# Perceiver block: another opening for the cross-attention, norm rows from PSUM, router by sort and replace

**Profile.** The page is one execution under the profiler, slowest core; times in us unless marked ns, Lnnn a source line. Parts: engine busy times, 40 slices in busy tenths (PEclk is TensorE's granted clock), DMA queues, the critical chain, the costliest instruction groups (busy, mean ns, idle before and its releaser), DMA issues.

```text
span 132.0 us, 2454 instructions; the slowest of 8 cores (122.3 to 132.0 us)
## 1 busy us (share of the span) xinstructions
PE 108.9 (82%) x958; PEld 98.1 (74%) x958; DVE 65.6 (50%) x168; ACT 61.2 (46%) x131; POOL 78.5 (59%) x69
## 2 busy tenths in 40 slices
PE   5894079920999999999989729889899899999992
PEld 5793078910977888888878619759797899999991
DVE  1500507119665959596311880963888633333331
ACT  3200005320153677777496103795373677775430
POOL 5100033699354079796049970589990399999910
PEclk9999757997569999999999995999999999999999
DMA  2999889999998000063019999500000182000001
GB/s 63 218 111 234 241 142 116 296 283 347 361 422 348 17 0 0 5 226 131 5 53 338 307 430 422 243 5 5 0 0 0 25 332 79 5 0 0 0 2 40
DMA packets 5819, 19.31 MB, mean 146 GB/s; under 512 B 1072, under 2 KB 2992, under 8 KB 4144
## 3 DMA queue, kind: packets, MB, share of 16 engines
q1 hardware_dynamic: 5808, 19.17, 47.0%
HBM read 19.03 MB, written 0.13 MB: 145 GB/s over the span
## 4 chain that ended last, share of the span: by engine, by line
PE 55%; DVE 19%; SPq 14%; DMA 7%; issue 2%; ACT 1%; DVEq 0%
DMA ct<-in_ctxT 7%; PE ps L960 7%; PE ps L904 6%; PE ps L906 5%; PE ps L905 5%; SPq L374 4%; SPq L372 4%; PE ps L1152 3%; PE ps L1158 3%; PE ps L1153 3%; PE ps L968 3%; PE ps L1012 3%; PE ps L1063 3%; DVE xn L672 3%; PE ps L1025 3%; PE ps L1076 3%
## 5 line engine op out<-in xcount | busy, mean ns | idle before, releaser
L457 POOL TENSOR_TENSOR fw_l<-fw_raw,fw_h 128x768 fp32r<-128x768 f32 (+2 forms) x30 | 50.1, 1712 | 12.2 <-ACT fw_h L482 12.2
L482 ACT ACTIVATE fw_h<-fw_raw 128x768 fp32r<-128x768 f32 (+2 forms) x30 | 21.9, 790 | 0.0
L960 PE MATMUL ps<-ct_h,qu_h 128*128 128x258 f32 x32 | 9.8, 324 | 6.1 <-DVE qb_left L711 6.1
L428 POOL TENSOR_TENSOR ct_h<-ct,zero 128x516 fp32r<-128x516 f32 x4 | 4.2, 1047 | 18.0 <-DMA ct<-in_ctxT 14.7
L912 PE MATMUL ps<-ident 128*128 128x128 f32 x82 | 13.4, 321 | 1.6 <-POOL ident L409 1.6
L912 PEld LDWEIGHTS ps<-ident 128*128 128x128 f32 x82 | 12.7, 234 | 2.2 <-POOL ident L409 1.6
L1152 PE MATMUL ps<-fw_h,x_h 128*128 128x384 f32 (+1 forms) x38 | 13.4, 354 | 0.2 <-ACT x_h L482 0.2
L520 ACT ACTIVATE ps<-ps,mx 128x257 f32<-128x257 f32 x16 | 7.1, 444 | 13.2 <-DVE mx L736 13.2
L877 DVE TENSOR_TENSOR hT_l<-ps,hT_h 128x384 fp32r<-128x384 f32 (+1 forms) x10 | 5.3, 529 | 15.8 <-ACT hT_h L482 15.8
L1153 PE MATMUL ps<-fw_l,x_h 128*128 128x384 f32 (+1 forms) x38 | 12.7, 334 | 0.0
L960 PEld LDWEIGHTS ps<-ct_h,qu_h 128*128 128x128 f32 x32 | 6.9, 216 | 6.5 <-DVE qb_left L711 6.4
(11 more groups left out here) (146 smaller groups left out, 257.7 us busy)
## 6 DMA issues: line engine op xcount, KB each, us to landing
fw_raw<-in_ffn SPq DMA_DIRECT2D x9, 1152.0 KB, 10.6
ct<-in_ctxT SPq DMA_DIRECT2D x4, 258.0 KB, 13.3
wq<-in_wqT SPq DMA_DIRECT2D x2, 512.0 KB, 6.2
wk<-in_wk SPq DMA_DIRECT2D x1, 1024.0 KB, 12.3
cn<-in_ctx SPq DMA_DIRECT2D x4, 256.0 KB, 10.0
wv<-in_wvT SPq DMA_DIRECT2D x1, 1024.0 KB, 12.7
wo<-in_woT SPq DMA_DIRECT2D x1, 1024.0 KB, 14.5
lw<-in_lwT SPq DMA_DIRECT2D x1, 1024.0 KB, 16.0
```

The lines of the kernel that those rows point to most:

```text
L428: nc.gpsimd.tensor_tensor(hi, raw, zero[:, 0:1, None].broadcast_to(list(raw.shape)), ALU.add).then_inc(done, 1)
L457: nc.gpsimd.tensor_tensor(fw_l[s][:, w], fw_raw[s][:, w], f32(fw_h[s][:, w]), ALU.subtract).then_inc(fw_low, 1)
L482: return nc.scalar.activation(dst, src, ACT.Identity)
L960: mm(ps[:, t, 0:NKP], qu_h[:, kc, b, t * P:(t + 1) * P], c[b % 2][:, kc, :], start=kc == 0 and c is ct_h, stop=False)
```

**Timings so far.**

- time, median of 3: 131.47 us
- profiled execution, slowest core (6): its span: 132.0 us
- spans of the 8 cores: 122.3 to 132.0 us
- busy: PE, DVE, ACT, POOL: 108.9, 65.6, 61.2, 78.5 us
- granted TensorE clock, mean of core 6: 0.935 of full
- granted clock in 0-10, 10-20, 20-30, 30-40 us: 1.00, 0.73, 0.93, 0.66
- PE busy in the same four stretches: 7.96, 3.82, 7.06, 6.48 us
- HBM read: 19.03 MB

**Task.**

```python
# x (32, 32, 256), ctx (32, 257, 256), all fp32
x = x + xattn(layernorm(x), ctx)       # 16 heads of 64; softmax over 257 keys; biases bq, bk, bv, bo
x = x + linear_attn(layernorm(x))      # 16 heads of 16, causal, phi = softplus + 1e-6
x = x + moe(layernorm(x))              # 8 experts of 352, top 2, and a shared expert of 704

def moe(x):
    scores = softmax(x @ gate_w.T)
    topk_w, topk_i = top_k(scores, 2)
    topk_w = topk_w / (topk_w.sum(-1) + 1e-20) * 2.5
    combine = zeros.at[arange(T), topk_i].set(topk_w)
    g = silu(x @ w_gate) * (x @ w_up)              # per expert
    y = einsum('te,etd->td', combine, g @ w_down)
    return y + swiglu(x, sw_gate, sw_up, sw_down)  # shared expert
```

**Change tried.** The loads that spread one row over all partitions (bo, and the last context row of each batch) go: the last rows of the four batches are loaded as 4 rows on ACT's queue and spread by a matmul with a selection matrix, and bo enters the output bank by a matmul with one row. wq is one load of whole rows, wk two; contexts follow in another order, and biases, gate and small loads stand nearer to their use. The folds use eight banks instead of four. Batch 0's scores are made from unsplit fp32 operands, and softmax steps of batch 0 are interleaved with the folds of the second half. The last-key copies, the key bias and the split of the gate go to POOL. The second norm reads its rows in PSUM, and they are kept afterwards. The router's rank by comparisons becomes a sort (`max`) and `match_replace`.

```diff
-HIGH_AT = (((0, 0),), ((0, 1),), ((0, 2),), ())
+HIGH_AT = ((), ((0, 0),), ((0, 1), (0, 2)), ((1, 0), (1, 1)))
-WARM = {"start": 9, "probs": 4, "norm": 10, ...}
+WARM = {"start": 4, "norm": 8, ...}
-        FOLD_BANK = ((4, 5), (6, 7))
+        FOLD_BANK = (((4, 5), (6, 7)), ((1, 2), (3, 0)))
 # loads (sync)
-            for i in range(2):
-                w = slice(i * H * DK // 2, (i + 1) * H * DK // 2)
-                sp.dma_start(wq[:, :, w], a["wqT"][:, :, w]).then_inc(wq_ld[i], 16)
-            ...
-            sp.dma_start(bo_sb[:], a["bo"].partition_broadcast(P)).then_inc(ld["bias"], 16)
-            sp.dma_start(gate[:], a["gateT"]).then_inc(ld["bias"], 16)
-            sp.dma_start(wk[:], a["wk"]).then_inc(ld["wk"], 16)
-            for b in range(NB):
-                sp.dma_start(ct[:, b], ...)
-                sp.dma_start(cn[:, b], ...)
-                sp.dma_start(cn_last[:, b], a["ctx"][b, NK - 1].partition_broadcast(P)).then_inc(cn_ld[b], 16)
+            sp.dma_start(wq[:], a["wqT"]).then_inc(ld["wq"], 16)
+            sp.dma_start(bq_sb[:], a["bq"]).then_inc(ld["bq"], 16)
+            for i in range(2):
+                w = slice(4 * i, 4 * i + 4)
+                sp.dma_start(wk[:, w], a["wk"][:, w]).then_inc(wk_ld[i], 16)
+            sp.dma_start(bk_sb[:], a["bk"]).then_inc(ld["bk"], 16)
+            load_ct(0)
+            load_ct(1)
+            load_cn(0)
+            load_ct(2)
+            ...
 # GpSimd
+            def keep_last(b):
+                pool.wait_ge(ct_ld[b], 16)
+                nc.gpsimd.tensor_copy(c_last[:, b, :], ct[:, b, :, NK - 1]).then_inc(c_last_ready, 1)
+            keep_last(0)
+            split_ct(1)
+            pool.wait_ge(last_copied, 2)
+            split_cn(0)
+            split_ct(2)
+            split_cn(1)
+            ...
 # ScalarE
+            act.dma_start(last_rows[:], a["ctx"][:, NK - 1, :]).then_inc(ld["last"], 16)
+            def fold_copies(g, dt):
+                act.wait_ge(qu_made, KC * g + dt + 1)
+                for odd in range(2):
+                    copy(folded_first(dt, g, odd), made_fold(g, dt, odd)[:, :, 0]).then_inc(qu0_ready, 1)
+                for odd in range(2):
+                    copy(folded(qu_h, dt, g, odd), made_fold(g, dt, odd)[:, :, 1:]).then_inc(qu_high, 1)
+            fold_copies(0, 0)
+            fold_copies(0, 1)
+            fold_copies(1, 0)
+            exp(0, 0)
+            exp(0, 1)
+            fold_copies(1, 1)
+            exp(0, 2)
+            exp(0, 3)
 # VectorE
-                if g == 0:
-                    ...
-                    for b in range(NB):
-                        dve.wait_ge(ct_ld[b], 16)
-                    V.tensor_copy(c_last[:], ct[:, :, :, NK - 1]).then_inc(c_last_ready, 1)
-                    V.tensor_tensor(x_bo[:], x[:], bo_sb[:], ALU.add).then_inc(x_bo_ready, 1)
+            query_bias()
+            maximum(0, 0)
+            fold_low(1, 0, 0)
+            maximum(0, 1)
+            fold_low(1, 0, 1)
+            normalize(0, 0)
+            normalize(0, 1)
+            ...
-            layernorm(1, ps[:, O_BANK, 0:D], x2[:])
+            layernorm(1, ps[:, O_BANK, 0:D])
+            V.tensor_copy(x2[:], ps[:, O_BANK, 0:D]).then_inc(rows_kept, 1)
 # router
-                st.link(V.tensor_reduce(rsm[:, 1:2], rl[:, 1, :], AX.X, ALU.add))
-                ...
-                st.add(V.tensor_tensor(rgt[:, 0], of_f, of_e, ALU.is_gt))
-                st.link(V.tensor_tensor(req[:, 0], of_f, of_e, ALU.is_equal))
-                ...
-                st.link(V.tensor_reduce(rank[:], rgt[:, 1], AX.X, ALU.add))
+                st.add(V.max(top8[:, 0, :], rl[:, 1, :]))
+                ...
+                st.add(V.match_replace(rl[:, 2, :], top8[:, 1, :], rl[:, 1, :], 0.0))
+                ...
+                st.link(V.tensor_scalar(comb[:], rl[:, 3, :], rsm[:, 5:6], None, ALU.mult))
             hidden(0)
-            share()
             hidden(1)
 # TensorE
+            for i in range(2):
+                for b in (2 * i, 2 * i + 1):
+                    ins = mm(ps[:, LAST_BANK[i], (b - 2 * i) * D:(b - 2 * i + 1) * D], sel4[:, b, :], last_rows[:],
+                             start=True, stop=True)
+            def scores_first(t):
+                ...
+                for kc in range(KC):
+                    ins = mm(ps[:, S_BANK + t, 0:NKP], qu0[:, kc, t * P:(t + 1) * P], ct[:, 0, kc, :],
+                             start=kc == 0, stop=kc == KC - 1)
             fold(1, 0)
             ...
+            scores_first(0)
+            scores_first(1)
             fold(1, 1)
-            pe.wait_ge(ct_split, 2)
-            scores(0, 1)
-            pe.wait_ge(qb_ready, 2)
-            scores(0, 0)
-            ...
+            transpose_probs(0, 0)
+            scores(1, 0)
+            scores_first(2)
+            scores_first(3)
+            transpose_probs(0, 1)
+            scores(1, 1)
+            transpose_probs(0, 2)
+            transpose_probs(0, 3)
+            scores(1, 2)
+            scores(1, 3)
-            mm(ps[:, O_BANK, 0:D], ident[:], x_bo[:], start=True, stop=False)
+            mm(ps[:, O_BANK, 0:D], ident[:], x[:], start=True, stop=False)
+            mm(ps[:, O_BANK, 0:D], sel4[0:1, 0, :], bo_row[:], start=False, stop=False)
```

More of the change, by code:

```diff
@@ L54 @@
 PIECES = 3
-HIGH_AT = (((0, 0),), ((0, 1),), ((0, 2),), ())
+BKD = 130
+SCORES_IN = ((0, 0), (0, 1), (1, 0), (0, 2), (0, 3), (1, 1), (1, 2), (1, 3))
+HIGH_AT = ((), ((0, 0),), ((0, 1), (0, 2)), ((1, 0), (1, 1)))
 HIGH_AFTER = {1: ((5, 1), (5, 2)), 2: ((6, 0), (6, 1)), 3: ((6, 2), (7, 0)), 4: ((7, 1), (7, 2)),
               5: ((8, 0), (8, 1)), 6: ((8, 2), (9, 0)), 7: ((9, 1), (9, 2))}
-WARM = {"start": 9, "probs": 4, "norm": 10, "features": 7, "mask": 1, "halves": 1, "divide": 3, "copy": 2,
-        "center": 4}
+WARM = {"start": 4, "norm": 8, "features": 7, "mask": 1, "halves": 1, "divide": 3, "copy": 2, "center": 4}
 QX_BY = {"vector": ((0, 4), (4, 8)), "scalar": ((7, 8), (2, 4)), "pool": ((4, 7), (0, 2))}
@@ L259, in f32 @@
             return ap.bitcast(F32)
-        ld = {n: sem(f"{n}_loaded") for n in ("x", "bias", "wk", "wv", "wo", "lw")}
-        wq_ld = [sem(f"query_weights_loaded{i}") for i in range(2)]
+        ld = {n: sem(f"{n}_loaded") for n in ("x", "last", "wq", "bq", "bk", "bv", "bo", "gate", "wv", "wo", "lw")}
+        wk_ld = [sem(f"key_weights_loaded{i}") for i in range(2)]
         ct_ld = [sem(f"context_transposed_loaded{b}") for b in range(NB)]
@@ L419, in _ @@
                                                 pattern=[[1, T]], channel_multiplier=-1))
-            st.link(nc.gpsimd.memset(lower[:], 1.0))
-            st.link(nc.gpsimd.affine_select(out=lower[:], in_=lower[:], compare_op=ALU.is_gt, fill=0.0,
-                                            base=0, pattern=[[1, E], [-1, E]], channel_multiplier=0))
             assert st.n == ALL_MASKS, st.n
+            pool.wait_ge(ld["bk"], 16)
+            for j in range(2):
+                rows = slice(DK * j, DK * j + DK)
+                nc.gpsimd.tensor_copy(bkd[rows].rearrange("p (i c) -> p i c", c=BKD)[:, :, j:P:T],
+                                      bk_sb[rows, :].rearrange("p (i j) -> p i j", i=2)).then_inc(bkd_ready, 1)
+                pool.wait_ge(bkd_ready, j + 1)
             def split(hi, lo, raw, done, n):
@@ L507, in _, with exp @@
             copy_rowsT(0)
[L508 to L514, removed]
+            for i in range(2):
+                act.wait_ge(last_made, i + 1)
+                copy(cn_last[:, 2 * i:2 * i + 2, :], ps[:, LAST_BANK[i], :].rearrange("p (b d) -> p b d", d=D)
+                     ).then_inc(last_copied, 1)
+            def fold_copies(g, dt):
[4 more added lines that the diff above has]
+                    copy(folded(qu_h, dt, g, odd), made_fold(g, dt, odd)[:, :, 1:]).then_inc(qu_high, 1)
+            def exp(b, t):
+                act.wait_ge(bias_ready, biases(b, t))
+                nc.scalar.activation(ps[:, S_BANK + t, 0:NK], ps[:, S_BANK + t, 0:NK], ACT.Exp,
+                                     bias=mx[:, b, t:t + 1], scale=SCALE, accum_out=psum_e[:, b, t:t + 1]
+                                     ).then_inc(exp_done, 1)
             def exps(b):
                 for t in range(QT):
-                    act.wait_ge(bias_ready, b * 2 + t // 2 + 1)
-                    nc.scalar.activation(ps[:, t, 0:NK], ps[:, t, 0:NK], ACT.Exp, bias=mx[:, b, t:t + 1],
-                                         scale=SCALE, accum_out=psum_e[:, b, t:t + 1]).then_inc(exp_done, 1)
+                    exp(b, t)
             def attended(b):
+                act.wait_ge(c_last_ready, b + 1)
                 for dt in range(KC):
@@ L547, in _ @@
             attended(NB - 1)
-            for c in (1, 2):
-                for i in range(PIECES):
-                    high(c, i)
+            high(1, 2)
+            for i in range(PIECES):
+                high(2, i)
             guess(1)
@@ L601, in _ @@
```

(90 more changed lines are left out.)

188 lines of the change are left out of this document (93 added, 95 removed).

**Forecast.** Loads and the vector engine were taken to bound the opening, then PE until the first attention ends. From 131.5 us, less 13 (opening), 2.8 (norm) and 1.5 (router), came 114.2; predicted 114.5 us, range 109 to 121.

**Outcome.** New time over old: 0.8984, so faster.

The changed kernel takes 121.77 us (median of 4 runs, 117.37 to 126.79) against 131.94 us (130.4 to 133.07) before; the ratio is 0.8984, 95% interval 0.8803 to 0.9165. That is 14 us less.

A forecast was written before the change was run, and what follows sets the result against it.

The forecast's parts named there:

- The opening, counted at 13 us: Start through first attention: earlier wk, no query-bias wait, batch 0 overlapped, less 1 to 2 us given back; net 13 us.
- The two waits of PE: Opening: PE stands from near 11 us until wk lands at 17.4 us, then 6.15 us for the query bias.
- wk 4 to 5 us earlier: Opening loads: without spread loads and with wk in halves ahead of the contexts, wk comes 4 to 5 us earlier.
- 1 to 2 us, some of it perhaps at half clock: Opening: loss expected from ACT's extra fold copies and the unsplit fp32 scores, 1 to 2 us.
- The interleaving of batch 0, counted at 3 to 4 us: Opening: batch 0's softmax beside the last fold and batch 1's scores, with eight fold banks, saves 3 to 4 us.
- The norm, counted at 2.8 us for reading PSUM: Second norm: reading PSUM instead of writing its halves from SBUF in 3.56 us saves about 2.8 us.
- The router, counted at 1.5 us: Router: without the 1.82 us comparison and the separate share, with PE's projections beside it, 1.5 us saved.
- the router loses the 1.82 us comparison: Router: the comparison that took 1.82 us goes; part of the 1.5 us counted there.
- should only move: Feed-forward: only shifts earlier, since earlier steps release its splits and loads; no saving of its own counted.
- the rival in which they hold the end near 130 us: POOL's 50 us of weight splits cannot start earlier, opening at half clock: near 130 us; chance of within 2% 0.04.

**Why the prediction was right and where it was not.**

The forecast was 114.5 us, 109 to 121 us, faster. The changed kernel took 117.4 and 117.9 us against 131.5, and the direction and most of the size were right: about 14 us gained where 17.3 were counted. That the number came so near is in part luck, as the opening gave less than counted and the norm more. The main cause of the measured outcome is the opening, which with the router gave 9 of the 14 us: with the second norm reading SBUF again and the weight splits at their old times, so that the opening and the router alone were new, the kernel took 122.65 us. The other 5 us come from the second norm. The steps one by one:

**The opening, counted at 13 us, gave 9 at most.** The two waits of PE, for the weights wk and for the query bias, were named rightly. The vector engine (DVE) works through its program in order, and there a copy of the last keys, which needs the fourth context's load, stood ahead of the query bias. Moving that copy behind the softmax, with nothing else changed, brought the kernel before from 131.5 to 126.3 us; the new list of loads alone, with the copy left in place, brought it to 123.4 us. These are two ways out of one wait. In the kernel before, the copy began between 20.5 and 29.2 us depending on the core, and the slowest core sets the time; with the new list alone it began between 19.1 and 20.8 us. So much of the gain is that the cores end together (spans of 122.3 to 132.0 before, 114.5 to 116.2 after). Part of it is PE's clock, which the prediction had only as a loss: behind the 6.15 us wait three of batch 0's scores took 4.25 us, where three at the upper level take 2.2 us, and the slowest core's mean granted clock went from 0.935 to 1.00.

**The failed step is what was to follow from wk's earlier landing.** The estimate "wk 4 to 5 us earlier" held: on the slowest cores it had landed by 13.3 us instead of 17.4 us. But the folds, the matmuls that use it, began at 16.11 us instead of 17.44 us, 1.3 us earlier, because the query projection ahead of them, which had ended near 11 us, now ended at 16.2 us. The sum has no term for that. Four matmuls with only 4 rows, which spread the last context rows, stood ahead of the transposes for 3.7 us, and the projection then took 6.41 us on the slowest core, 0.20 us for each of 32 instructions (4.95 to 6.41 us over the cores). With these matmuls moved behind the projection and nine instead of four warm-up matmuls at the start, it took 3.81 us, 0.12 us each, on six of eight cores. The prediction had given back "1 to 2 us, some of it perhaps at half clock", and named ACT's copies and the scores for it, not the projection. How much of the missing 4 us this makes was not measured on the whole kernel; cores with the faster projection ended 1 to 2 us earlier. Nor did it pay here that the last rows no longer come as spread loads: with the spread loads of the last rows put back, the matmuls that replaced them left out and nine warm-up matmuls, the cores whose clock stayed near 1.00 ended at 111.7 to 114.6 us, against 114.5 to 116.2.

**The interleaving of batch 0, counted at 3 to 4 us, is worth 2.1 to 3.4, but for another reason.** It was counted as work that runs side by side. With batch 0 done one step after the other the kernel took 119.7 to 121.0 us, yet only the cores whose clock fell were later (117.7 to 119.3 us); those that kept it ended at 114.7 to 116.0 us, no later than with the interleaving. What it buys is that PE's clock holds. As the new list of loads alone gave 8.1 of the 9 us, the unsplit scores, the extra copies and the four-row matmuls probably cost most of it again; no run shows their cost by itself.

**The norm, counted at 2.8 us for reading PSUM, gave 5, and not for that reason alone.** The mechanism of the loss was right: DVE's two writes from SBUF took 3.55 us while GpSimd (POOL) split weights, and 0.73 us from PSUM. Missed was what follows, that PE stands meanwhile and runs the next matmuls at the lower clock level (3.95 us instead of 2.07 for 16); the two together are 4.7 us. Missed too was that another line of the same diff, the table that says when ACT makes the high parts of the weights, removes the same loss by letting POOL finish just before the norm writes (0.06 us on the slowest core). With the norm put back to SBUF alone the time was 117.57 us; with the schedule put back alone 118.0; with both 122.65. The Trainium skill, "SBUF — State Buffer", section "Who interferes with whom", says that a `tensor_scalar` of DVE in a 2-port mode and a GpSimd instruction exclude each other for a whole instruction, while one that takes no second SBUF port does not contend; the 3.55 against 0.73 us beside the same run of splits agree.

**The router, counted at 1.5 us, gave 0.7.** The step that missed is "the router loses the 1.82 us comparison". The sort and the replace that took its place are short, 0.17 us and 0.15 us. But a stall of 1.8 us moved rather than went: before, the first comparison with two SBUF inputs took 1.82 us; after, the addition with two SBUF inputs took 1.88 us, and both ended with the split of GpSimd that was running. The lines of after, DVE and then POOL:

```profile
81.32 0.17 DVE L896 MAX8 top<-rl 128x8 f32<-128x8 f32 x1 [0.37 <-ACT rl L660]
...
81.58 0.27 DVE L899 COPY top<-top 128x2 f32<-128x2 f32 x1
81.76 1.88 DVE L900 SCALAR_TENSOR_TENSOR rsm<-top,rsm 128x1 f32<-128x1 f32 x1
...
83.75 0.15 DVE L903 MATCH_REPLACE8 rl<-top,rl 128x8 f32<-128x8 f32 x1
```

```profile
78.21 5.42 POOL L495 TENSOR_TENSOR fw_l<-fw_raw,fw_h 128x768 fp32r<-128x768 f32 x3
```

The split ends at 83.63 and the addition at 83.64. The same section of the Trainium skill ("SBUF — State Buffer", "Who interferes with whom") says that a DVE instruction with two SBUF inputs contends with a GpSimd instruction that reads SBUF; the trace agrees. No kernel was run to take this stall away, so its worth on the path is not known. The stretch from the third norm's statistics to the first hidden chunk stayed at 7.6 us; the 0.7 us come behind it, probably because the separate share no longer stands before the second hidden chunk; that is read from the chains, and no run shows it.

**The feed-forward "should only move"** was right: POOL's splits, 50.1 us in both kernels, kept pace with it, and the rival in which they hold the end near 130 us did not come.

**What to carry to other kernels.**

A late load hurts through the in-order program of the engine that stands for it; moving that one instruction gave 5 us at no cost, and it can be tried before the loads are touched. When two lines of a change can each remove the same stall, undo them one at a time and together: here each alone looked worthless, and the pair was worth 5 us. When an overlap of work pays, look whether it pays through hidden work or through a clock that does not fall: cores with the same program and different clocks tell. Look for stalls of DVE that end exactly when a GpSimd instruction ends, and ask of a shorter sequence of operations which of its members still has two SBUF inputs.

**What the runs showed of the hardware.**

- Behind four-row matmuls the projection ran at the lower level of PE's clock. In the changed kernel PE was busy with them (four matmuls, eight instructions) from 4.93 to 8.7 us, and on the slowest core the projection then ran at 0.20 us an instruction until about 16 us; with them behind it, and nine full-array warm-up matmuls at the start instead of four, it ran at 0.12 us from about 8.5 us on, on six of eight cores. With the new list of loads alone, core 0 had reached the upper level (the eight instructions took 1.99 us, not 3.78), and the granted clock fell to 0.50 in the projection behind them. But they are not shown to be the cause: in the kernel before, which has none, the projection took 5.3 to 6.7 us on five of eight cores.
- The granted clock in the profile reads 1.00 both for the projection at 0.20 us and for the one at 0.12 us, so in these two stretches it is the length of a matmul that tells the level.
- A third level exists beside these: with the spread loads back in the queue, a granted clock of 0.81 held from about 14 us to the end (four score instructions took 0.53 to 0.54 us, 0.48 at the full level), and spans were 8 to 10 us longer. In the two variants whose projection ran mostly at the upper level (this one, and the one with the spreading matmuls behind the projection), it met some cores in nine of ten executions; in the variants with the norm and the schedule put back, singly and together, it met none of twelve. The kernel before met it in 2 of 21 executions, the changed kernel in 2 of 4, and the kernel before with DVE's order changed in 2 of 4. Whether an earlier upper level brings it on was not tested. The Trainium skill, "TensorE: Matmul & The Clock Gate", section "Seeing it yourself", describes a peak-current limiter that holds a die at 13/16 of the clock when three of its cores run dense matmuls; the level agrees with the 0.81 of the trace, though here it often held only two neighbouring cores of a die.
- A shorter opening can thus come with a slower kernel: with the spreading matmuls behind the projection, the four cores with a projection of 3.81 us and a clock of 1.00 ended at 114.4 us (median) against 115.6, but the median of all executions was 126.2 us against 121.8.
